# Group norm and per-sample 3x3 convolution: stores issued by ScalarE, loads by SyncE, a reordered opening, wider spreading and a second bank set at the end

**Trace summary.** The page is one execution under the profiler, slowest core; times in us unless marked ns, Lnnn a source line. Parts: engine busy times, 40 slices in busy tenths (PEclk is TensorE's granted clock), DMA queues, the critical chain, the costliest instruction groups (busy, mean ns, idle before and its releaser), DMA issues.

```text
span 801.8 us, 25099 instructions
## 1 busy us (share of the span) xinstructions
PE 651.1 (81%) x11138; PEld 293.2 (37%) x11138; DVE 684.6 (85%) x582; ACT 571.8 (71%) x706; POOL 580.0 (72%) x545
## 2 busy tenths in 40 slices
PE   0388888898788889888878888889878878988894
PEld 0133333343333334333333433334433433433341
DVE  3658889999898998898999978898989989899954
ACT  2887777778777777877777777777887767688630
POOL 5466897787789777788877758877868886687700
PEclk9998999999999999999999979999999999999996
DMA  9944999999999999999999989999999999999557
GB/s 370 429 177 208 397 406 387 399 412 411 405 409 406 393 403 397 404 410 411 415 406 395 403 348 409 394 387 403 421 405 410 398 418 374 391 406 420 221 243 275
DMA packets 21036, 304.24 MB, mean 379 GB/s; under 512 B 2337, under 2 KB 4033, under 8 KB 4929
## 3 DMA queue, kind: packets, MB, share of 16 engines
q1 hardware_dynamic: 20448, 302.00, 91.8%
q10 hardware_dynamic: 480, 0.64, 0.2%
HBM read 151.64 MB, written 150.99 MB: 377 GB/s over the span
## 4 chain that ended last, share of the span: by engine, by line
DMA 28%; DVE 19%; PE 19%; POOL 16%; issue 8%; ACT 5%; SPq 1%; POOLq 0%; DVEq 0%; ACTq 0%
DMA x_sb<-x_in 28%; DVE x_sb L419 13%; POOL sums L243 11%; PE c_ps L513 6%; PE ab_ps L489 5%; DVE strip_max L381 5%; ACT f_sb L323 3%; PE ab_ps L480 3%; PE ab_ps L501 3%; PE c_ps L520 2%; POOL sm L260 1%; DVE tapw L412 1%; ACT fields L334 1%; POOL w_fold L267 1%; ACT sums L314 1%
## 5 line engine op out<-in xcount | busy, mean ns | idle before, releaser
L419 DVE SCALAR_TENSOR_TENSOR x_sb<-c_ps,zbias,x_sb 128x1536 f32<-128x1536 f32 x192 | 346.5, 1805 | 13.6 <-PE c_ps L513 13.6
L381 DVE TENSOR_REDUCE strip_max<-x_sb 128x3 f32<-128x1536 f32 x192 | 333.3, 1739 | 0.0
L243 POOL TENSOR_TENSOR sums<-sums,x_sb 128x1152 f32<-128x1152 f32 x120 | 317.2, 2643 | 7.1
L306 ACT ACTIVATE squares<-x_sb,ref 128x2304 bf16<-128x2304 f32 x128 | 283.0, 2211 | 13.0 <-DVE ref L392 10.9
L513 PE MATMUL c_ps<-fields,tapw 32*128 32x384 f32 x1536 | 190.7, 545 | 24.9 <-DVE x_sb L419 22.8
L480 PE MATMUL ab_ps<-x_sb,w_fold 128*32 128x480 f32 (+2 forms) x1536 | 164.6, 545 | 10.0 <-ACT fields L334 7.4
L489 PE MATMUL ab_ps<-f_sb,stw 128*32 128x294 f32 x1536 | 123.8, 461 | 54.2 <-ACT f_sb L323 54.2
L243 POOL TENSOR_TENSOR sums<-x_sb 128x1152 f32<-128x1152 f32 x60 | 158.5, 2642 | 0.0
L501 PE MATMUL ab_ps<-s_sb,const_sb 32*32 32x288 f32 x6144 | 151.8, 423 | 2.1 <-issue 1.7
L314 ACT ACTIVATE sums<-sums 128x1152 f32<-128x1152 f32 (+1 forms) x64 | 78.0, 1219 | 81.5 <-POOL sums L243 81.5
L334 ACT ACTIVATE fields<-ab_ps 128x1152 f32<-128x1152 f32 x64 | 72.4, 1132 | 86.2 <-PE ab_ps L501 86.2
(11 more groups left out here) (42 smaller groups left out, 261.0 us busy)
## 6 DMA issues: line engine op xcount, KB each, us to landing
x_out<-x_sb SPq DMA_DIRECT2D x63, 2304.0 KB, 10.0
x_sb<-x_in SPq DMA_DIRECT2D x62, 2304.0 KB, 15.9
x_sb<-x_in SPq DMA_DIRECT2D x6, 768.0 KB, 9.8
x_out<-x_sb SPq DMA_DIRECT2D x3, 768.0 KB, 4.7
const_sb<-const_in ACTq DMA_DIRECT2D x1, 545.5 KB, 6.0
w_sb<-w_in ACTq DMA_DIRECT2D x1, 64.0 KB, 9.3
vec_sb<-vec_in ACTq DMA_DIRECT2D x1, 2.5 KB, 7.5
wf_sb<-wf_in ACTq DMA_DIRECT2D x1, 16.0 KB, 7.7
```

Source lines behind the costliest of these rows:

```text
L243: nc.gpsimd.tensor_tensor(to, quarter(h, 0) if j == 1 else to, quarter(h, j), ALU.add).then_inc(summed, 1)
L306: nc.scalar.activation(squares[:], half(h)[:, j * QPIX:(j + 1) * QPIX], ACT.Square, bias=ref[:, m % NX:m % NX + 1], scale=-1.0, accum_out= ...
L381: nc.vector.tensor_reduce(strip_max[:, p, :], blocks, AX.XY, ALU.max).then_inc(maxed, 1)
L419: nc.vector.scalar_tensor_tensor(part, c_ps[:, :, 0:GPIX], zbias[:], part, ALU.add, ALU.add).then_inc(c_added, 1)
```

**Old kernel.**

| what | before |
|---|---|
| median of 3 runs | 801.64 us |
| the profiled execution: its own time, its span | 803.64 us, 801.8 us |
| busy: TensorE, VectorE, ScalarE, GpSimd | 651.1, 684.6, 571.8, 580.0 us |
| busy share of the DMA engines in 40 slices of the span (tenths) | `9944999999999999999999989999999999999557` |
| HBM read, written | 151.64 MB, 150.99 MB |
| chain that ended last, by engine | DMA 28%, DVE 19%, PE 19%, POOL 16% |

**Computes.**

```python
def _gn(v, G=32, eps=1e-5):                      # v is (32, 128, 96, 96) float32
    g = v.reshape(B_, G, C_ // G, H_, W_)
    m = jnp.mean(g, axis=(2, 3, 4), keepdims=True)
    s = jnp.var(g, axis=(2, 3, 4), keepdims=True)
    return ((g - m) / jnp.sqrt(s + eps)).reshape(v.shape)

def _L0_conv_ref(x, w1, b1, wk, bk, b_adap, w_fuse, b_fuse):   # x = _gn(input), Cm = 32
    f = relu(_conv1x1(x, w1, b1))                              # 128 -> 32 channels
    pooled = x.reshape(N, C, 3, H // 3, 3, W // 3).max(axis=(3, 5))
    g = relu(_conv1x1(pooled, w1, b1))
    W_dyn = wk * g[:, :, None] + bk                            # per sample: (32, 32, 3, 3)
    y = conv_general_dilated(f, W_dyn, padding 1, one group per sample) + b_adap
    return _conv1x1(y, w_fuse, b_fuse)                         # 32 -> 128 channels

x = x + _L0_conv_ref(_gn(x), ...)
```

**Patch.** Stores leave SP's queue for ScalarE's: the store of half t-2 is issued after `take_f(t)`, and SP only issues loads, each waiting for the store of the half that held its slot. The constants come in two loads, the averaging weights first; the reference of sample 0 is computed when those have landed. The total of half 0 goes to VectorE, the mixing weights `stw` to GpSimd behind the first folding, and `tapsel` is loaded ready made. TensorE runs eight extra products (`rouse`) while it waits for the first folded weights. `spread` issues one 32x128 product where it issued four 32x32 ones. In the last step the middle group uses the bank set `ab_ps`. `sum_ref` and `take_ref` move one group later.

```diff
@@ -192,27 +197,12 @@
                 wait(sp, x_stored[h % SLOTS], stored(h) - 16)
                 sp.dma_start(half(h), dram(x_d, h)).then_inc(x_loaded[h % SLOTS], 16)
 
-            def store(h):
-                sp.wait_ge(c_added, GROUPS * (h + 1))
-                sp.dma_start(dram(out_d, h), half(h)).then_inc(x_stored[h % SLOTS], 16)
-
-            def store_group(h, g):
-                sp.wait_ge(c_added, GROUPS * h + g + 1)
-                to = dram(out_d, h).rearrange("p (q w) -> p q w", q=CHUNKS)[:, :, g * GPIX:(g + 1) * GPIX]
-                sp.dma_start(to, group(h, g)).then_inc(x_stored[h % SLOTS], 16)
-
             for h in range(HALVES):
                 for j in range(3):
                     sp.dma_start(strip(h, j), dram(x_d, h)[:, j * SPIX:(j + 1) * SPIX]
                                  ).then_inc(x_first[3 * h + j], 16)
-            for h in range(HALVES, SLOTS):
+            for h in range(HALVES, STEPS):
                 load(h)
-            for h in range(STEPS - 1):
-                store(h)
-                if 1 <= h and h - 1 + SLOTS < STEPS:
-                    load(h - 1 + SLOTS)
-            for g in range(GROUPS):
-                store_group(STEPS - 1, g)
             for h in range(STEPS - SLOTS, STEPS - 1):
                 sp.wait_ge(x_stored[h % SLOTS], stored(h))
             sp.wait_ge(x_stored[(STEPS - 1) % SLOTS], stored(STEPS - 1) + 16 * (GROUPS - 1))
@@ -242,6 +232,15 @@
                 to = sums[h % 2][:, 0:SUMPIX]
                 nc.gpsimd.tensor_tensor(to, quarter(h, 0) if j == 1 else to, quarter(h, j), ALU.add
                                         ).then_inc(summed, 1)
+
+
+            def projections():
+                flat = stw[:].rearrange("p k m -> p (k m)")
+                nc.gpsimd.tensor_tensor(stt[:], mask_t, bk.to_broadcast([P, 96]), ALU.mult).then_inc(t_masked, 1)
+                nc.gpsimd.tensor_tensor(flat, mask_s, wk.to_broadcast([P, 96]), ALU.mult).then_inc(s_masked, 1)
+                pool.wait_ge(t_masked, 1)
+                pool.wait_ge(s_masked, 1)
+                nc.gpsimd.tensor_tensor(flat, flat, stt[:], ALU.add).then_inc(stw_ready, 1)
 
             CHAIN = 10
 
...
@@ -271,8 +270,9 @@
             for h in range(HALVES):
                 pair(h, 0)
                 pair(h, 1)
-            pool.wait_ge(w_loaded, 64)
+            pool.wait_ge(w_loaded, 80)
             fold_weights(0)
+            projections()
             for h in range(HALVES, EARLY):
                 pair(h, 0)
                 pair(h, 1)
@@ -281,18 +281,20 @@
                 ahead = t + AHEAD < STEPS
                 if ahead:
                     sum_quarter(t + AHEAD, 1)
+                    sum_quarter(t + AHEAD, 2)
                 if k == 1 and n + 1 < N:
                     fold_weights(n + 1)
                 if ahead:
-                    sum_quarter(t + AHEAD, 2)
                     sum_quarter(t + AHEAD, 3)
 
         @block.scalar
         def _(act):
-            nc.scalar.dma_start(const_sb[:], const_d).then_inc(w_loaded, 16)
+            nc.scalar.dma_start(const_sb[:, 0:SEL], const_d[:, 0:SEL]).then_inc(avg_loaded, 16)
             nc.scalar.dma_start(vec_sb[:], vec_d).then_inc(w_loaded, 16)
             nc.scalar.dma_start(wf_sb[:], wf_d).then_inc(w_loaded, 16)
             nc.scalar.dma_start(w1_sb[:], w1_d).then_inc(w_loaded, 16)
+            nc.scalar.dma_start(const_sb[:, SEL:NCONST], const_d[:, SEL:NCONST]).then_inc(w_loaded, 16)
+            nc.scalar.dma_start(tapsel[:], tapsel_d).then_inc(w_loaded, 16)
             act.wait_ge(warm_zeroed, 1)
             nc.scalar.activation(warm[:], warm[:], ACT.Square)
 
...
@@ -334,11 +337,20 @@
                 nc.scalar.activation(fields[t % 2][:].rearrange("p (c w) -> p c w", c=PIECES),
                                      ab_ps[:, :, 0:TPIX], ACT.Copy).then_inc(fields_ready, 1)
 
+            def store(h):
+                act.wait_ge(c_added, GROUPS * (h + 1))
+                nc.scalar.dma_start(dram(out_d, h), half(h)).then_inc(x_stored[h % SLOTS], 16)
+
+            def store_group(h, g):
+                act.wait_ge(c_added, GROUPS * h + g + 1)
+                to = dram(out_d, h).rearrange("p (q w) -> p q w", q=CHUNKS)[:, :, g * GPIX:(g + 1) * GPIX]
+                nc.scalar.dma_start(to, group(h, g)).then_inc(x_stored[h % SLOTS], 16)
+
             act.wait_ge(stats_zeroed, 1)
             for h in range(HALVES):
                 square(h, 0)
                 square(h, 1)
-                total(h)
+            total(1)
             square(2, 0)
             square(2, 1)
             act.wait_ge(f_zeroed, 1)
@@ -346,6 +358,8 @@
                 if 1 <= t and t + AHEAD - 1 < STEPS:
                     total(t + AHEAD - 1)
                 take_f(t)
+                if t >= 2:
+                    store(t - 2)
                 if t + AHEAD < STEPS:
                     square(t + AHEAD, 0)
                 take_st(t)
...
@@ -354,23 +368,23 @@
                 if t + AHEAD < STEPS:
                     square(t + AHEAD, 1)
                 take_fields(t)
+            store(STEPS - 2)
+            for g in range(GROUPS):
+                store_group(STEPS - 1, g)
 
...
-                nc.vector.tensor_scalar(stt[:], mask_t, bk, None, ALU.mult).then_inc(masked, 1)
-                nc.vector.tensor_copy(tapsel[:], tapsel0).then_inc(tapsel_init, 1)
-                dve.wait_ge(masked, 1)
-                nc.vector.scalar_tensor_tensor(stw[:].rearrange("p k m -> p (k m)"), mask_s, wk, stt[:],
-                                               ALU.mult, ALU.add).then_inc(stw_ready, 1)
+            def take_zbias():
                 dve.wait_ge(zb_summed, 1)
                 nc.vector.tensor_tensor(zbias[:], zb_ps, bfuse, ALU.add).then_inc(zb_ready, 1)
-                dve.wait_ge(tapsel_init, 1)
                 dve.wait_ge(zb_ready, 1)
+
+            def first_total():
+                dve.wait_ge(summed, 2)
+                nc.vector.tensor_reduce(stats[:, 0, 0:1], sums[0][:], AX.X, ALU.add).then_inc(totalled, 1)
 
             def strip_maximum(h, j):
                 m, p = h // HALVES, 3 * (h % HALVES) + j
@@ -416,15 +430,16 @@
 
             def add(h, g):
                 part = group(h, g)
-                nc.vector.scalar_tensor_tensor(part, c_ps[:, :, 0:GPIX], zbias[:], part, ALU.add,
+                nc.vector.scalar_tensor_tensor(part, c_banks(h, g)[:, :, 0:GPIX], zbias[:], part, ALU.add,
                                                ALU.add).then_inc(c_added, 1)
 
-            weights()
             take_ref(0)
             for h in range(HALVES):
                 for j in range(3):
                     strip_maximum(h, j)
             pool_maxima(0)
+            first_total()
+            take_zbias()
             take_stats(0)
             take_ref(1)
             strip_maximum(2, 0)
@@ -442,8 +457,6 @@
                 if ahead:
                     strip_maximum(t + AHEAD, 0)
                 product(t - 1, 1)
-                if k == 0 and n + 2 < N:
-                    take_ref(n + 2)
                 if c:
                     add(t - 1, 1)
                 if ahead:
@@ -451,6 +464,8 @@
                 product(t - 1, 2)
                 if k == 1 and n + 1 < N:
                     take_gates(n + 1)
+                if k == 0 and n + 2 < N:
+                    take_ref(n + 2)
                 if k == 0 and n < N:
                     take_tapw(n)
                 if c:
@@ -481,6 +496,15 @@
                                             x_sb[:, n % NX, lo * WID:hi * WID], start=True, stop=True)
                 last.then_inc(a_summed, 1)
 
+
+            def rouse():
+                for u in range(2):
+                    for q in range(CHUNKS):
+                        last = nc.tensor.matmul(ab_ps[q * CM:(q + 1) * CM, u, 0:5 * WID], w1_sb[:, 0:CM],
+                                                x_sb[:, 0, 0:5 * WID], start=True, stop=True)
+                last.then_inc(roused, 1)
+                pe.wait_ge(roused, 1)
+
             def project(t):
                 pe.wait_ge(f_ready, NA * (t + 1))
                 for kh in range(3):
@@ -497,20 +521,19 @@
                 for kw in range(3):
                     for c in range(PIECES):
                         rows = slice(32 * c, 32 * c + 32)
-                        for q in range(CHUNKS):
-                            last = nc.tensor.matmul(ab_ps[32 * q:32 * q + 32, c, 0:TPIX].rearrange(
-                                                        "p (r w) -> p r w", w=WID),
-                                                    sel[rows, q, kw, :], s_sb[rows, :, kw:kw + WID],
-                                                    start=(kw == 0), stop=(kw == 2))
+                        last = nc.tensor.matmul(ab_ps[:, c, 0:TPIX].rearrange("p (r w) -> p r w", w=WID),
+                                                sel[rows, kw, :], s_sb[rows, :, kw:kw + WID],
```

(69 more changed lines are left out.)

**Predicted.** The prediction took DMA, at 404 GB/s, to bound the kernel through its middle. It summed 801.6 - 9.5 (opening) - 1.5 (end) - 1 (loads no longer waiting for the next store) = about 789 us, range 779 to 798.

**After the run.** Change in run time: -3.6%.

The changed kernel takes 774.29 us (median, 768.33 to 778.13) against 801.94 us (800.58 to 806.74) for the kernel before in the same measurement: ratio 0.9638, 95% interval 0.9565 to 0.9712. The profiled execution took 773.98 us with a span of 772.1 us. The forecast was 789 us with 779 to 798. Ratios leave out a few slower executions that the medians include, so the two need not agree.

The account below looks back on a forecast made before the run.

Parts of the forecast that it names:

- DMA bounds this kernel through its long middle.: Middle, 100 to 300 us: transfers hold 0.99 of the DMA engines at 404 GB/s, with every compute engine below that.
- Gains can come only at the opening and the end.: Whole kernel: the change takes no bytes away, so only idle DMA time, in the opening and at the end, can shrink.
- The opening, 9.5 us: Opening, 30 to 75 us: earlier statistics of sample 0 and an earlier first refill load remove 9.5 us of idle time.
- The end, 1.5 us: End: the second bank set hides product groups of 1.71 us, but the last stores queue behind one another; 1.5 us gained.
- The 32x128 spreading is off the path.: Middle: the 32x128 spreading is off the path there; no gain was counted for it.
- Loads that no longer wait for the next store, 1 us gained: Refill loads: no longer waiting for the next store may give 1 us more.
- The rival, a loss of rate from mixed queues: DMA engines: mixed reads and writes cost 3% of 404 GB/s over 650 us, adding 19.5 us; about 808; chance 0.08.

**Why the prediction was wrong.**

The prediction gave 789 us (its terms add up to 789.6), with the gain in the opening and at the end; the change measured 774.29. Its direction was right, but its reason for the middle was not: two moves that it counted nothing for give 773.71 us by themselves.

- **"DMA bounds this kernel through its long middle."** This is the step that failed. It rested on a DMA busy share of 0.99 at 404 GB/s. The same transfers, on the same single queue, moved 417 GB/s from 100 to 700 us (401 before) once two moves in the order of work were made: TensorE's reference product one column group later, and GpSimd's second partial sum ahead of its folding. With these two alone the kernel took 773.71 us, ratio 0.9649 (0.9594 to 0.9704), against 0.9638 (0.9565 to 0.9712) for the whole change. The main cause of the measured outcome is therefore the order of work in the step: the middle was held by two loops between engines of 23.8 and 23.6 us per sample where they close. One ran through store, refill load of 16.5 us, reference product, two additions and the next store; the other through GpSimd's folding and sums, ScalarE's total and evictions, and TensorE's projections. With the later reference alone the second loop still stood, and the kernel took 788.75 us. Taken out of the changed kernel, the move of the reference cost 10.9 us (785.21) and the order of the sums nothing (774.26). Why nothing is not shown: both kernels run at 22.9 us per sample, and in the changed one the chain of waits runs through a store's landing (14.97 us) and its refill (16.99 us) and no longer through GpSimd's sums. That 773.71 and 774.29 agree is chance: the whole change also gains in the opening and loses about 12 us by splitting the queues.
- **The pace explains the rate.** From the first store to that of half 56, 28 samples of 9.44 MB took 663.0 us before, which is 399 GB/s, and 633.6 us with the two moves alone, which is 417. The rate before was the pace of the loops, not a limit of the transfers. The Trainium skill says in "Perfetto Trace Analysis", section "Identifying the Most-Contended Engine", that DMA occupancy misleads because there are 16 DMA engines, and to use HBM utilization instead. These traces agree: the share was already 0.98 at 401 GB/s, and 1.00 at 417.
- **"Gains can come only at the opening and the end."** Of the 29.7 us between the spans, 21.4 lie between the first store and that of half 56; 15.4 of them after the store of half 3. The later reference and the order of GpSimd's sums, both edits of the diff, were in no term of the sum.
- **The opening, 9.5 us.** The mechanism was right and the size small. Statistics were due at 22.2 and came at 23.01, as ScalarE's total waited 1.56 us for VectorE's. The first store was due at 58.2, behind ScalarE's eviction of step 2. That eviction began at 53.21 instead of 62.52, and the store went at 54.61, right behind VectorE's third addition to the half. The refill was due at 66 and went at 61.83. By the store of half 3, 12.7 us had been gained.
- **The end, 1.5 us.** The mechanism was right, the size too large. VectorE's last addition ends 6.3 us after the store of half 62 instead of 10.0, but the last three stores then take 6.7 us to land instead of 4.7 (medians). From that store to the end of the span it is 13.9 us instead of 14.1. The 1.6 us gained from the store of half 56 on do not measure this edit: kernels with the same end took from 73.3 to 78.1 us there.
- **"The 32x128 spreading is off the path."** Wrong in the changed kernel: with the narrow spreading put back it took 785.12 us, 10.8 more.
- **Loads that no longer wait for the next store, 1 us gained.** Wrong in sign in the changed kernel. With all its stores back on SP's queue it took 762.61 us (ratio 0.9454, 0.9406 to 0.9503), so the split costs about 12 us there. On the kernel before, the split alone gave 0.9944. The refills of the split kernel wait for landings, 675.0 us in total, and a store takes 14.6 us to land instead of 12.5; but a refill takes 14.9 instead of 17.0, and the sum is the same. A store goes out 0.5 us in the mean after its half's last addition, where it was 0.03 on one queue, so ScalarE's order hardly delays it. The Trainium skill says in "DMA: Bandwidth & Descriptors", section "Rules for kernel authors", that spreading transfers over several issuing engines does not raise bandwidth, because they share the same 16 DMA engines. The runs agree: on two queues and on one, the kernel before moved 404 and 401 GB/s, the changed one 410 and 418.
- **The rival, a loss of rate from mixed queues.** It was given 8 in 100 and is partly there: 410 GB/s with the split, 418 without, hidden behind a gain that the forecast did not see. Whether the mixing or the wait for landings causes it was not told apart.

Open: why the split costs about 12 us in the changed kernel, and why the wide spreading is worth 10.8 us with the split. The change on one queue is 11 us faster than the two moves alone. Their profiled spans differ by 13.4 us: 6.8 up to the first store, 4.4 from there to the store of half 56, 2.1 behind it. Which edits bring the last two was not tried, nor were the eight extra products of the opening.

**What to carry to other kernels.**

A DMA share of 0.98 does not show that bandwidth is the limit: look whether steps alternate in length, and follow the chain of waits for one full period; if it closes on itself, the rate may be the loop's pace, and a run that opens the loop tells. Several loops can have nearly the same period, as two did here (23.8 and 23.6 us), so opening one brings only part, and the next must be looked for in the new trace. Time an edit both added to the old kernel and taken out of the new one: the order of the sums was worth 15 us in the one and nothing in the other.

**What the runs showed of the hardware.**

- Busy share hardly grades DMA work near the top: in 100 to 700 us, 0.98 went with 401 GB/s, 0.99 with 410, 1.00 with 417 and 418.
- Two queues moved no more than one: 404 GB/s, in an execution 8 us below the median, against 401 in the kernel before, and 410 against 418 in the changed one.
- With two queues a store of 2.36 MB took 14.6 us to land and a load 14.9; on one queue they took 12.5 and 17.0, the same 29.5 us together.
- One queue for loads and stores that waits for each store to land before it issues the next load is costly even with 2.36 MB transfers: 306 GB/s and 994.82 us.
